# Four transformer layers on one core: the residual of two FFNs added by TensorE, layer norm read from PSUM, and GpSimd's weight work behind the layer norm's output

## The chip, the cores and the metric

The kernel runs on the 8 cores of one Trainium2 chip. Each core has five engines with instruction queues of their own (TensorE or PE, VectorE or DVE, ScalarE or ACT, GpSimd or POOL, SyncE or SP), which wait for each other by semaphores. Every core runs the same program on its eighth of the batch, and no core talks to another. The metric is the device time in microseconds of the slowest core; lower is better.

## The reference

The input is x of 32 x 256 x 128, float32. Eight blocks follow each other, each of the form x = layernorm(x + block(x)), without gain or bias:

```python
x = ln(x + attn0(x))   # 16 heads, scores times a cosine matrix, probabilities plus their roll
x = ln(x + ffn0(x))    # silu(x w1) * (x w2) -> gelu(h1) -> gelu(h2) -> w3, ternary weights, 128 -> 512 -> 128
x = ln(x + attn1(x))   # 16 heads
x = ln(x + ffn1(x))    # low rank: gelu((x U1) V1 + b1) U2 V2 + b2, rank 32, width 512
x = ln(x + attn2(x))   # one head
x = ln(x + ffn2(x))    # mixture of 8 experts, top 2, silu gate, and a shared expert
x = ln(x + attn3(x))   # softmax over the 8 heads, not over the keys
x = ln(x + ffn3(x))    # mixture of 8 experts, top 2: z = (x W1)(x W2), g sigmoid(g) l, W3
```

## The kernel before

A core holds its four batch rows (1024 tokens) in SBUF for the whole run, as `xres`: 8 tiles of 128 tokens by 128 features. Most blocks take them in two steps (`STEPS`) of four tiles (`TPI`), that is 512 tokens. The layers are called a0, f0, a1, f1, a2, f2, a3, f3. For each engine the program writes out one list of instructions, layer by layer, and the order in this list is the order in which the engine runs them; a wait at its head holds all that is behind it. `W(s, name, i, per, n)` gives the count that a semaphore has when step i of the layer has done n of its `per` events. Counts of `x_done` and `bn` run on through all layers.

The end of a step. TensorE writes the block's output into a bank of PSUM and signals `out_full`. In f0 and f1 the bank is 4, and `add_out` (L2026, its add is L2030) has VectorE add x to it into the SBUF tile `r`. `layer_norm` (L1895) then takes statistics of `r` (bn_stats, L1898, then bn_aggr, L1902), waits for GpSimd's `inverse_std` (L598: add epsilon, raise to -1/2), and writes the new x with four tensor_scalar instructions (L1907), each of which counts up `x_done`. `turn_x` (TensorE, L1167) waits for `x_done` of the step that it transposes; ScalarE copies the transposed x out of bank 5.

Many fp32 products are done in three fp32r products of an upper and a lower part. The upper parts of weights are rounded copies by ScalarE (`split_upper`, L747), the lower parts are differences. GpSimd makes most of these (`lower_part`, L628), up to 4.5 us each, from two SBUF tensors into a third. GpSimd's list for each layer begins with `start`, a wait for the first `bn` of the last step before it: that is the moment at which the last layer norm of the layer before begins. Behind it stand memsets of the value tiles (a1: L638, a3: L658), the spread of the query and key weights (`spread`, in f0 and f1), and lower parts of weights (in a2: 0 to 2 of the MoE weights; in f2: the other five; in f3: two of the last FFN's). In a3 two more lower parts follow the first step's `inverse_std`.

The start of f2: VectorE routes (`pick`, L2157 to L2178, 13 operations on 128x32 tiles) before the first product of the gated branch (L2229), for which TensorE waits.

a3: per step there are four units u (two batch rows times two key blocks). For each, VectorE takes the maximum over the heads and subtracts it (`maximum`: L2313, L2315), ScalarE takes the exponential (L1083), TensorE sums over heads (L1694), VectorE inverts the sum (L2322), and GpSimd multiplies the 128x2048 probabilities by it (L696, signalling `p_done`); of u = 3 VectorE does five heads (L2326) and GpSimd three. Then TensorE makes the context (L1709). While step 0 runs, VectorE also makes the lower parts of the next step's queries and keys (`lower_parts`, L2207, both tensors from SBUF). In step 0 `layer_norm` comes after `maximum(1, 0)` and before `maximum(1, 1)`.

The start of f3: VectorE's gates (L2368), their lower parts `z_lower` (L2372, two SBUF inputs), and one lower part of a weight, L2391, then gates again.

## Time and profile before

| | us |
|---|---|
| runs (3) | 782.8, 780.0, 780.53 |
| median | 780.53 |
| the profiled execution | 783.61 |
| its span, slowest core (5) | 781.8 |
| its spans, all cores | 770.6 to 781.8 |
| TensorE's granted clock, by core | 0.920 to 0.937 of full |

All views are of core 5 in the profiled execution. PE is a matmul, PEld a weight load; "idle before" is the time that the engine stood before an instruction, with what ended it. A row of the timeline merges equal neighbours (xcount), so its time may hold short gaps. A matmul of fp32 by fp32 shows as two records, a transpose as one.

### The profile page before, as it was taken

What the parts mean: (1) busy time and instruction counts of PE and PEld (TensorE: products, weight loads), DVE (VectorE), ACT (ScalarE), POOL (GpSimd) and SP (SyncE); (2) the same over time, 40 slices, a digit from 0 to 9 for tenths busy, and PEclk for the clock granted to TensorE, in tenths of its full rate; (3) what the DMA queues carried; (4) which work ended last, traced back from release to release, by engine and by line L of the source; (5) the groups of instructions that cost most, each with busy time, mean ns of one, the idle gap of its engine ahead of it and who ended that gap; (6) DMA issues with size and microseconds to landing.
All of it is one profiled execution on the core that took longest, in us unless ns stands there. A gap on an engine that the chain in (4) does not pass through costs nothing.

```text
span 781.8 us, 10418 instructions; the slowest of 8 cores (770.6 to 781.8 us)
## 1 busy us (share of the span) xinstructions
PE 665.7 (85%) x3724; PEld 476.3 (61%) x3724; DVE 512.8 (66%) x934; ACT 387.2 (50%) x621; POOL 231.2 (30%) x186
## 2 busy tenths in 40 slices
PE   5799989997999974767999999595465999999995
PEld 3566547785666423535775776363353888878884
DVE  4887744325688334387657657897966866687664
ACT  4587785532777543434554555672241433343330
POOL 3156640001000033163663664153685000000000
PEclk9999999997799797698999999798797899999998
DMA  2221000000000080000000000920000000000000
GB/s 62 69 84 31 21 2 1 1 0 1 2 2 3 2 234 2 0 1 0 1 1 0 1 1 7 319 54 1 0 1 0 1 1 1 1 14 1 1 1 13
DMA packets 23493, 18.34 MB, mean 23 GB/s; under 512 B 3801, under 2 KB 22162, under 8 KB 23442
## 3 DMA queue, kind: packets, MB, share of 16 engines
q1 hardware_dynamic: 23442, 17.68, 8.0%
q8 instruction: 30, 0.49, 0.3%
q14 instruction: 21, 0.17, 0.1%
HBM read 17.02 MB, written 0.52 MB: 22 GB/s over the span
## 4 chain that ended last, share of the span: by engine, by line
PE 65%; DVE 18%; ACT 6%; issue 6%; SPq 3%; DMA 1%; POOL 1%; POOLq 0%; DVEq 0%; ACTq 0%
PE banks L1340 15%; PE banks L1373 6%; PE banks L1777 5%; PE banks L1788 5%; PE banks L1615 4%; PE banks L1197 4%; DVE xres L1907 4%; PE banks L1250 4%; PE banks L1797 3%; PE banks L1209 3%; PE banks L1233 2%; SPq L459 2%; DVE neg_max L1954 2%; PE banks L1694 2%; DVE mid L2315 2%
## 5 line engine op out<-in xcount | busy, mean ns | idle before, releaser
L1340 PE MATMUL banks<-xTr,early_r 128*128 128x512 f32 (+1 forms) x368 | 107.9, 413 | 6.8 <-DVE early L2229 6.8
L1954 DVE TENSOR_REDUCE neg_max<-banks 128x4 f32<-128x1024 f32 x64 | 78.3, 1223 | 29.4 <-PE banks L1209 22.7
L690 POOL TENSOR_TENSOR early<-early 128x512 f32<-128x512 f32 (+1 forms) x48 | 71.4, 1513 | 55.4 <-DVE early L2229 43.7
L1340 PEld LDWEIGHTS banks<-xTr,early_r 128*128 128x128 f32 (+1 forms) x368 | 68.5, 191 | 29.1 <-DVE early L2229 7.2
L601 POOL TENSOR_TENSOR rstd<-mv,epsc 128x4 f32<-128x4 f32 x12 | 2.4, 198 | 260.6 <-DVE mv L1902 260.6
L776 ACT ACTIVATE early<-banks 128x1024 f32<-128x1024 f32 x64 | 64.8, 1013 | 5.9 <-PE banks L1233 5.6
L2236 DVE TENSOR_TENSOR early_r<-early,wg_upper 128x512 fp32r<-128x512 f32 (+2 forms) x52 | 43.5, 843 | 35.5 <-ACT wg_upper L1012 35.5
L1197 PE MATMUL banks<-xT,aug 128*128 128x256 f32 x192 | 57.5, 430 | 3.4 <-ACT xT L740 1.9
L1107 ACT ACTIVATE mid<-banks,early 128x512 f32<-128x512 f32 x32 | 22.0, 688 | 74.7 <-PE banks L1340 71.2
L1907 DVE TENSOR_SCALAR xres<-r,mv,rstd 128x128 f32<-128x128 f32 x48 | 44.6, 1007 | 11.2 <-POOL rstd L603 11.2
L1340 PE MATMUL banks<-xTr,w_upper 128*128 128x512 f32 x128 | 43.9, 426 | 7.1 <-DVE mid L2368 6.4
L1209 PE MATMUL banks<-k_p,q_p 64*128 64x256 f32 (+1 forms) x256 | 35.1, 354 | 13.4 <-DVE neg_max L1954 10.7
L696 POOL TENSOR_TENSOR mid<-mid 128x2048 f32<-128x2048 f32 (+1 forms) x8 | 33.4, 4177 | 38.5 <-DVE mid L2322 38.4
L1197 PEld LDWEIGHTS banks<-xT,aug 128*128 128x128 f32 x192 | 37.2, 213 | 11.0 <-ACT xT L740 2.3
L1209 PEld LDWEIGHTS banks<-k_p,q_p 64*128 64x128 f32 (+1 forms) x256 | 21.3, 203 | 35.2 <-issue 16.0
L1373 PE MATMUL banks<-early_r,w_upper 128*128 128x512 f32 x128 | 41.7, 400 | 0.1
L1694 PE MATMUL banks<-mid,ident 128*128 128x256 f32 x128 | 34.4, 429 | 7.4 <-ACT mid L1083 7.3
L2229 DVE TENSOR_TENSOR early<-banks,early 128x512 f32<-128x512 f32 (+2 forms) x52 | 35.5, 683 | 5.9 <-PE banks L1340 5.8
L1003 ACT ACTIVATE early<-banks 128x512 f32<-128x512 f32 (+2 forms) x52 | 31.1, 597 | 13.1 <-PE banks L1340 10.7
L1694 PEld LDWEIGHTS banks<-mid,ident 128*128 128x128 f32 x128 | 27.5, 219 | 15.0 <-ACT mid L1083 9.6
L1250 PE MATMUL banks<-early 128*32 128x256 f32 x512 | 36.5, 405 | 0.0
L609 POOL TENSOR_TENSOR rstd<-mv,epsc 128x2 f32<-128x2 f32 x8 | 1.7, 214 | 117.3 <-DVE mv L1983 117.3
(268 smaller groups left out, 1547.9 us busy)
## 6 DMA issues: line engine op xcount, KB each, us to landing
early<-in_L_ffn_h_wT SPq DMA_DIRECT2D x8, 256.0 KB, 3.1
early<-in_L_ffn_W SPq DMA_DIRECT2D x2, 1024.0 KB
early<-in_L_ffn_Wg SPq DMA_DIRECT2D x2, 1024.0 KB
early<-in_L_ffn_Wl SPq DMA_DIRECT2D x2, 1024.0 KB
mid<-in_L_ffn_Wg SPq DMA_DIRECT2D x1, 1408.0 KB, 9.4
mid<-in_L_ffn_Wu SPq DMA_DIRECT2D x1, 1408.0 KB, 13.1
mid<-in_L_ffn_Wd SPq DMA_DIRECT2D x2, 512.0 KB, 14.6
early<-in_L_ffn_W SPq DMA_DIRECT2D x2, 512.0 KB
```

Source lines behind the costliest of these rows:

```text
L690: pool.tensor_tensor(h, h, share2[0:n, j % 2, :], op=ALU.mult).then_inc(s["scaled"], 1)
L776: act.activation(pT[g % 2][:, 4 * pair:4 * pair + 4, :], banks[:, 0:2, :].rearrange("p b (k q) -> p (b k) q", k=2), ACT.Exp, scale=float(H ...
L1197: ins = pe.matmul(bk[:, j_ * S:(j_ + 1) * S], aug[:, j_, col, :], xT[:, o:o + S], start=True, stop=True)
L1209: ins = pe.matmul(bank[2 + m][:, q * S:(q + 1) * S], q_p[rows_, col, o + q * P:o + (q + 1) * P], k_p[rows_, col, o:o + S], start=True, sto ...
L1250: ins = pe.matmul(bank[4][32 * hh:32 * hh + 32, 0:S], vh[:, b % 2 * 2 + k, HU * j + hh, :], pT[g % 2][:, 2 * hh + k, :], start=(k == 0), s ...
L1340: ins = pe.matmul(to, w[a], x[:, b, :], start=(k == 0), stop=(k == 2))
L1373: ins = pe.matmul(bank[c][:, :], w[a][:, k, c * P:(c + 1) * P], h[part][:, k, :], start=((part, k, a) == (0, 0, 0)), stop=((part, k) == OR ...
L1694: ins = pe.matmul(bank[6 + u % 2][:, 0:S], ident[:, :], e3[u][:, h, :], start=(h == 0), stop=(h == HEADS3 - 1))
L1777: ins = pe.matmul(bank[2 + c][:, :], WGr[a][f][:, e, c * P:(c + 1) * P], z3r[e % 2][:, b, f, :], start=(f == 0 and n == 0), stop=(f == 1 a ...
L1907: dve.tensor_scalar(xs_of(i, t, 1), r[:, t:t + 1, :], mv[:, t, 0:1], rstd[:, 1, t:t + 1], ALU.subtract, ALU.mult).then_inc(s["x_done"], 1)
L1954: dve.tensor_reduce(neg_max[:, g % 2, :, 2 * pair:2 * pair + 2].rearrange("p q b -> p b q"), banks[:, 2:4, :].rearrange("p b (q n) -> p b ...
L2236: dve.tensor_tensor(h2r[1][b][0:n, c, :], h2[b][0:n, c, :], h2r[0][b][0:n, c, :].bitcast(F32), ALU.subtract)\
```

## The change

In f0 and f1 TensorE adds the residual: for each of the four tiles a matmul of `ident` by `xres` into bank 4 before the block's own products. `add_out` and its semaphore `resid` go; `layer_norm` gets its source as an argument and reads bank 4. Since the bank is now read until the new x is written, its next writers wait for `x_done` instead of `resid`: the output matmuls of f0 and f1, and in a2 the third projection of step 0.

GpSimd's list for each layer now begins with a wait for `x_done` of all steps before (not for the first `bn` of the last one), and the two lower parts in a3 after step 0 wait for that step's `x_done`. GpSimd's products of 2048 columns in a3 are issued as two of 1024, with `p_done` on the second. In a3 `maximum(1, 1)` is moved into the layer norm of step 0, between the statistics and the wait for the inverse deviation.

```diff
@@ -629,7 +629,8 @@ gpsimd
         for l in LAYERS:
             s = sems[l]
-            start(pool, l)
+            if l != LAYERS[0]:
+                pool.wait_ge(common["x_done"], s["steps before"] * TPI)
@@ -693,6 +694,10 @@ gpsimd, step, a3
                     for u in range(4):
                         pool.wait_ge(*W(s, "rec", i, 4, u + 1))
                         h = OWN3 if u == 3 else 0
+                        if not h:
+                            pool.tensor_tensor(e3[u][:, 0:HEADS3 // 2, :], e3[u][:, 0:HEADS3 // 2, :], rden3[:, u % 2, :]
+                                               .rearrange("p (a n) -> p a n", a=1).broadcast_to([P, HEADS3 // 2, S]), op=ALU.mult)
+                            h = HEADS3 // 2
                         pool.tensor_tensor(e3[u][:, h:HEADS3, :], e3[u][:, h:HEADS3, :], rden3[:, u % 2, :]
...
@@ -710,6 +715,7 @@ gpsimd
                 if i == STEPS - 2 and l == "a3":
+                    pool.wait_ge(*W(s, "x_done", i, TPI, TPI))
                     lower_part(l, 0)
                     lower_part(l, 1)
@@ -1380,13 +1386,14 @@ tensor, ffn0
                 pe.wait_ge(*W(s, "a_evac", i, 12, 4 + 12))
-                pe.wait_ge(*W(s, "resid", i, 1, 1))
+                pe.wait_ge(*W(s, "x_done", i, TPI, 0))
                 pe.wait_ge(setup_done, PAIRS + 5)
                 for t in range(TPI):
+                    pe.matmul(bank[4][:, t * P:(t + 1) * P], ident[:, :], xres[:, i * TPI + t, :], start=True, stop=False)
                     for k in range(4):
                         ins = pe.matmul(bank[4][:, t * P:(t + 1) * P], hC[:, k, t * P:(t + 1) * P], w3s[:, k, :],
-                                        start=(k == 0), stop=(k == 3))
+                                        start=False, stop=(k == 3))
@@ -1420,9 +1427,11 @@ tensor, ffn1, widen
                 pe.wait_ge(s["a_evac"], (2, 4)[i])
-                pe.wait_ge(*W(s, "resid", i, 1, 1))
+                pe.wait_ge(*W(s, "x_done", i, TPI, 0))
...
+                for t in range(TPI):
+                    pe.matmul(bank[4][:, t * P:(t + 1) * P], ident[:, :], xres[:, i * TPI + t, :], start=False, stop=False)
@@ -1457,6 +1466,8 @@ tensor, attn2, project
                 else:
+                    if i == 0:
+                        pe.wait_ge(common["x_done"], s["steps before"] * TPI)
                     for t in range(TPI):
@@ -1892,10 +1901,10 @@ vector
-        def layer_norm(s, i, meanwhile=None):
+        def layer_norm(s, i, meanwhile=None, src=r):
             for t in range(TPI):
-                dve.bn_stats(stats[:, t, :], r[:, t, :]).then_inc(s["bn"], 1)
+                dve.bn_stats(stats[:, t, :], src[:, t, :]).then_inc(s["bn"], 1)
...
-                dve.tensor_scalar(xs_of(i, t, 1), r[:, t:t + 1, :], mv[:, t, 0:1], rstd[:, 1, t:t + 1],
+                dve.tensor_scalar(xs_of(i, t, 1), src[:, t:t + 1, :], mv[:, t, 0:1], rstd[:, 1, t:t + 1],
                                   ALU.subtract, ALU.mult).then_inc(s["x_done"], 1)
@@ -2023,13 +2032,7 @@ vector
-        def add_out(s, i, src):
-
-            dve.wait_ge(*W(s, "out_full", i, 1, 1))
-            dve.wait_ge(*W(s, "x_done", i, TPI, 0))
-            dve.tensor_tensor(r[:, :, :], src[:, :].rearrange("p (t c) -> p t c", t=TPI), xs_of(i, 0, TPI), ALU.add)\
-                .then_inc(s["resid"], 1)
-            dve.wait_ge(*W(s, "resid", i, 1, 2))
+        out_x = bank[4].rearrange("p (t c) -> p t c", t=TPI)
@@ -2055,7 +2058,8 @@ vector, ffn0
                 if i:
-                    layer_norm(s, i - 1)
+                    dve.wait_ge(*W(s, "out_full", 0, 1, 1))
+                    layer_norm(s, 0, None, out_x)
@@ -2066,8 +2070,8 @@
-                add_out(s, i, bank[4])
-            layer_norm(s, STEPS - 1, ahead)
+            dve.wait_ge(*W(s, "out_full", STEPS - 1, 1, 1))
+            layer_norm(s, STEPS - 1, ahead, out_x)
@@ -2075,8 +2079,8 @@ vector, ffn1
             for i in range(STEPS):
-                add_out(s, i, bank[4])
-                layer_norm(s, i)
+                dve.wait_ge(*W(s, "out_full", i, 1, 1))
+                layer_norm(s, i, None, out_x)
@@ -2339,7 +2343,7 @@ vector, attn3
                 for u in range(4):
-                    if u < 3:
+                    if u < 3 and (i, u) != (1, 0):
                         maximum(i, u + 1)
@@ -2353,7 +2357,7 @@
                 dve.wait_ge(*W(s, "resid", i, 2, 4 + 2))
-                layer_norm(s, i)
+                layer_norm(s, i, (lambda: maximum(1, 1)) if more else None)
```

In the program's head the semaphore `resid` is dropped from f0 and f1, and two increments with it.

## Rows read from the trace of the kernel before

**Rows 1.** The page: head, busy us, and L1907's group (busy us, mean ns).

```profile
span 781.8 us, 10418 instructions; the slowest of 8 cores (770.6 to 781.8 us)
...
PE 665.7 (85%) x3724; PEld 476.3 (61%) x3724; DVE 512.8 (66%) x934; ACT 387.2 (50%) x621; POOL 231.2 (30%) x186
...
L1907 DVE TENSOR_SCALAR xres<-r,mv,rstd 128x128 f32<-128x128 f32 x48 | 44.6, 1007 | 11.2 <-POOL rstd L603 11.2
```

**Rows 2.** The view of line 1907 alone: duration ns min/median/max, first and last start.

```profile
L1907 DVE TENSOR_SCALAR xres<-r,mv,rstd x48: 328/340/7405, 158.6 to 778.7; 128x128 f32<-128x128 f32 x48
```

**Rows 3.** Timeline, f1 to a2: start us, us, engine, line [idle before <-releaser].

```profile
283.66 0.66 PE L1167 MATMUL banks<-ident,xres 128*128 128x128 f32 x4 [0.69 <-DVE xres L1989]
...
295.72 1.36 ACT L747 CAST early_r<-mid 128x1408 fp32r<-128x1408 f32 x1 [5.35 <-DMA mid<-in_L_ffn_gate_w]
...
299.62 2.08 PE L1427 MATMUL banks<-v,early 128*128 128x128 f32 x8
...
301.74 0.69 DVE L2030 TENSOR_TENSOR r<-banks,xres 128x512 f32<-128x512 f32 x1 [12.51 <-PE banks L1427]
...
305.08 6.26 POOL L628 TENSOR_TENSOR early_r<-mid,early_r 128x1408 fp32r<-128x1408 f32 x2
...
305.15 6.79 DVE L1907 TENSOR_SCALAR xres<-r,mv,rstd 128x128 f32<-128x128 f32 x4 [1.40 <-POOL rstd L603]
...
307.40 1.13 PE L1470 MATMUL banks<-early 128*128 128x256 f32 x4 [1.23 <-ACT early L944]
...
311.99 1.12 PE L1167 MATMUL banks<-ident,xres 128*128 128x128 f32 x4 [3.46 <-DVE xres L1907]
...
313.63 0.48 ACT L953 ACTIVATE early<-banks,early 128x256 f32<-128x256 f32 x1
```

**Rows 4.** Timeline, end of attention 2 and start of the MoE FFN.

```profile
344.09 8.31 DVE L1907 TENSOR_SCALAR xres<-r,mv,rstd 128x128 f32<-128x128 f32 x4 [1.40 <-POOL rstd L603]
...
344.85 6.95 POOL L628 TENSOR_TENSOR mid_r<-mid,w_upper 128x1024 fp32r<-128x1024 f32 x3
...
352.32 0.18 DVE L2167 COPY rt<-banks 128x32 f32<-128x32 f32 x1
...
355.07 0.69 DVE L2229 TENSOR_TENSOR early<-banks,early 128x512 f32<-128x512 f32 x1
...
355.82 1.65 PE L1340 MATMUL banks<-xTr,early_r 128*128 128x512 f32 x3 [6.78 <-DVE early L2229]
```

**Rows 5.** Timeline, a3, step 0: a GpSimd product beside VectorE's lower part.

```profile
525.38 4.52 POOL L696 TENSOR_TENSOR mid<-mid 128x2048 f32<-128x2048 f32 x1 [2.95 <-DVE mid L2322]
...
525.57 4.88 DVE L2207 SCALAR_TENSOR_TENSOR q<-aug,rows,early 128x512 fp32r<-128x512 f32 x1 [0.27 <-ACT early L990]
```

**Rows 6.** Timeline, start of attention 3: the cleared value tiles and their first reader.

```profile
488.86 1.84 POOL L658 MEMSET early<- 128x1024 f32 x2
...
495.65 0.68 DVE L2305 TENSOR_TENSOR early<-banks,bv 128x512 f32<-128x512 f32 x1
```

**Rows 7.** Timeline, a3: GpSimd after step 0, and the end of step 1.

```profile
546.11 8.96 POOL L628 TENSOR_TENSOR early_r<-early,w_upper 128x2048 fp32r<-128x2048 f32 x2
...
583.09 3.11 POOL L696 TENSOR_TENSOR mid<-mid 128x768 f32<-128x768 f32 x1 [2.98 <-DVE mid L2322]
...
586.25 3.50 PE L1709 MATMUL banks<-mid,early 128*32 128x256 f32 x32 [1.38 <-POOL mid L696]
```

**Rows 8.** Timeline, end of attention 3 and start of the last FFN.

```profile
594.30 9.55 DVE L1907 TENSOR_SCALAR xres<-r,mv,rstd 128x128 f32<-128x128 f32 x4 [1.40 <-POOL rstd L603]
...
604.56 1.22 PE L1340 MATMUL banks<-xTr,w_upper 128*128 128x512 f32 x2 [6.40 <-DVE mid L2368]
...
606.46 2.28 DVE L2391 TENSOR_TENSOR early_r<-early,q 128x2048 fp32r<-128x2048 f32 x1
```

**Rows 9.** Timeline, first FFN, step 1: the output matmuls (16, two records each).

```profile
176.67 3.84 PE L1388 MATMUL banks<-early 128*128 128x128 f32 x32 [0.34 <-ACT early L881]
```

**Rows 10.** Windows view, 296 to 302 us; PEclk (share of full) is 0.50.

```profile
296.00:302.00 6.00, 4.38 (x13) 2.88 (x14) 0.26 (x1) 1.57 (x2) 0.00 (x0) 0.50 0.00 0
```

More of the change, by code:

```diff
@@ L329, in build @@
                "pv_full", "pv_evac", "rec", "rstd_ready", "zeroed", "ones"],
-        "f0": ["a_full", "a_evac", "v_full", "v_evac", "out_full", "resid", "w_upper", "w_lower", "x_upper", "x_lower",
+        "f0": ["a_full", "a_evac", "v_full", "v_evac", "out_full", "w_upper", "w_lower", "x_upper", "x_lower",
                "h_upper", "h_lower"],
-        "f1": ["a_full", "a_evac", "h_full", "h_evac", "out_full", "resid"],
+        "f1": ["a_full", "a_evac", "h_full", "h_evac", "out_full"],
         "a2": ["a_full", "a_evac", "s_full", "max_done", "exp_done", "rec", "t_full", "t_evac", "c_full", "c_evac",
@@ L1850, in _ @@
         dve.sem_inc(sems["f0"]["v_evac"], 2)
-        dve.sem_inc(sems["f0"]["resid"], 1)
-        dve.sem_inc(sems["f1"]["resid"], 1)
         dve.sem_inc(sems["a2"]["t_evac"], 2)
```

## The prediction

> **What bounds the kernel now.** First the page. TensorE is busy 665.7 of 781.8 us, VectorE 512.8, GpSimd 231.2 [rows 1]: most of the span is TensorE's own work, and an edit on another engine pays only where TensorE waits for it. One group stands out. The last step of layer norm (L1907, 48 instructions) takes 44.6 us, mean 1007 ns [rows 1], yet its median is 340 ns and its longest 7405 ns [rows 2]. At 340 ns each the 48 would take 16.3, so some 28 us is standing still, all in a few instructions.
>
> The timeline shows which. At the end of the low-rank FFN four of them take 6.79 where GpSimd splits weights (L628) for 6.26 [rows 3]; at the end of the next attention 8.31 beside GpSimd's 6.95 [rows 4]; in the middle of the last attention beside 8.96 [rows 7]; at its end 9.55 [rows 8]. Four undisturbed ones take 4 x 0.34 less their overlap, 1.1. VectorE stands while GpSimd holds something both need. The excess is 5.7, 7.2, 8.4 and 8.4 us. Those 29.7 us are what putting GpSimd behind `x_done` aims at. How much comes home depends on who is next in each place, so I take the places in order of time.
>
> **First FFN, step 0.** Four 128-column fp32 matmuls with `ident` are added to 16 of the same shape, which take 3.84 [rows 9]: 0.96 us. TensorE runs on without a gap here, so nothing hides them: **+0.96**. The removed add (0.69, L2030, as in [rows 3]) was VectorE's, off the path.
>
> **First FFN, step 1.** Again +0.96 on TensorE, -0.69 on VectorE. The projections of the next attention come 0.96 later, and ScalarE's scaling after them, for which VectorE waits before this layer norm ends; GpSimd's memset beside the last step goes away. Bounds 0 and +1.0, I take **+0.4**. The reader of PSUM is priced like the reader of SBUF (bounds +-0.1 us for a layer norm).
>
> **Low-rank FFN, step 0.** `widen(0)` now waits for the attention's last output, the one that releases `turn_x` (L1167) at 283.66 [rows 3], where it used to run before it; `turn_x` and the second step are queued behind its three groups of matmuls of 0.85 to 0.96 us, so they come some 2.5 us later. GpSimd's spread of the query and key weights also moves behind that output, so this step's inverse deviation is about 1 us late. Both are covered: ScalarE's next weight split waits for a DMA until 295.72 [rows 3], with 2 us to spare after my shift. **0**; it would cost up to 2.5 if the weights landed that much earlier.
>
> **Low-rank FFN, step 1, and the start of attention 2.** Here TensorE runs at half its clock, 0.50 of 2.4 GHz [rows 10], so four more matmuls cost as L1427's four, 2.08, and not 0.96; the add's 0.69 comes off behind them. From the end of `widen` (301.70) the first scores start at 307.40, held by projections and ScalarE, not by the layer norm; the first exponential comes at 313.63, 11.9 after `widen` [rows 3]. It waited for the maxima and for TensorE's transposes of the next x at 311.99, both behind L1907. Without the block `x_done` is there 3.9 after `widen`. The new wait ahead of `project(0, 2)`, behind which the scores are queued, is then over before ScalarE's keys allow the scores, 5.7 after `widen`. Scores, maximum and transposes take 2.2 more: exponential 7.9 after. 11.9 - 7.9 = 4.0 won, 2.0 paid: **-2.0**. If the clock stays at 2.4 GHz through `widen` (TensorE now works longer before it) it is -4.5; if the clock of the following slow stretch recovers too, another 2 to 3.
>
> **Attention 2 to MoE FFN.** L1907 gives back 7.2. Then comes routing: 13 tiny VectorE operations, 2.75 us from L2167 to L2229 [rows 4], the first use of the freed engine; TensorE waits for L2229, idle 6.78. Eight of the 13 read two SBUF tensors. GpSimd now starts its five splits (7.8 us) exactly there. L2207, also with two SBUF inputs, took 4.88 instead of 0.74 beside GpSimd's L696, ending just after it [rows 5]. So the block moves from L1907 into routing. One VectorE operation passing per GpSimd instruction gives L2229 at 355.0, none passing until GpSimd is done gives 355.4; it was 355.07. **0**, bounds -6.8 (not blocked: TensorE's whole wait) and +0.4.
>
> The Trainium skill ("SBUF — State Buffer", Who interferes with whom) says that a VectorE instruction with two SBUF inputs contends with a GpSimd instruction that reads SBUF, and that one with at most one SBUF input outside the two-port modes does not. By that rule the routing operations are blocked whatever their size, which speaks against this part of the change; no row shows such small ones beside GpSimd. By the rule the term is 0, without it -6.8.
>
> **Start of attention 3.** GpSimd clears the value tiles (1.84) at 488.86, long before VectorE's L2305 needs them at 495.65 [rows 6]. Behind `x_done` (495.74) they end near 497.7, and L2305 with the maxima behind it waits: **+2.0**, bounds +1.0 and +2.0 (later it could be only if the two memsets grew).
>
> **Halved products.** Two halves should take about 2.35 each against 4.52. In step 0 the first `lower_parts` operation of u = 3 (the one in [rows 5]) passes between the halves, but its sister is blocked by the second half; for u = 0 and 1 GpSimd ends about 0.2 later beside L2207. **+0.4**, bounds -0.6 and +1.
>
> **Attention 3, step 1.** Now: layer norm ends at 555.7 and only then comes `maximum(1, 1)`. After: `maximum(1, 1)` (4.5) runs while GpSimd makes the inverse deviation; x is done at about 550.5. VectorE, ScalarE and TensorE are 10 us ahead, but GpSimd starts its splits at 550.5, not 546.11. Its queue: 8.96 [rows 7], product 0 4.7, split 4.55, products 1 and 2 9.4 = 578.1, then the last product beside VectorE's L2326, 3.1: 581.3. It ended at 586.20, and TensorE's L1709 waited for it [rows 7]. GpSimd's queue is the new bound: **-4.9**, bounds -2 and -8.
>
> **Last FFN.** L1907 gives back 8.4, and TensorE's wait of 6.40 before 604.56 goes [rows 8]. But `z_lower` (L2372 twice) and L2391 (2.28) read two SBUF tensors, and two of GpSimd's splits, 4.5 each as in [rows 7], now run beside them from 595.4 to 604.5. With one passing at the boundary, `z_lower` is done at 605.4 instead of 606.5, and L2391 at 607.7 instead of 608.74. TensorE leads for a while, then waits for banks that VectorE frees. **-1.5**, bounds -0.5 and -7.
>
> **Sum.** 0.96 + 0.4 + 0 - 2.0 + 0 + 2.0 + 0.4 - 4.9 - 1.5 = -4.6. The profiled execution took 783.6 (span 781.8 and 1.8 around it), which gives 779.0. The runs' median, 780.53, lies 3.1 below it: **775.9 us**. A measurement of this kernel can tell about 0.5%, 3.9 us, from no change.
>
> **Rivals.** (a) *Operations that small are not blocked, and larger ones pass quickly.* For: every routing row is 0.16 to 0.19 us, none seen stalled. Against: none was seen beside GpSimd. MoE start -6.8, last FFN -7 instead of -1.5: 780.5 - 4.6 - 6.8 - 5.5 = 763.6. Chance 0.20. (b) *The blocks only move.* If VectorE never passes between GpSimd's instructions and attention 3 wins only 2: -4.6 + 0.4 + 1.0 + 2.9 = -0.3, so 780.2. For: one L1907 stood 7.4 us through four GpSimd instructions [rows 2, 4]. Against: attention 3's queue is a plain sum of rows. Chance 0.17. (c) *Slower: half a product costs more than half.* A 768-column product took 3.11 [rows 7], nearer to 2048's than its share. I read that as L2326's contention, but if a half costs 3.1 as well, six halves in step 1 add 4.4 to GpSimd's binding queue, and in step 0 the second halves run into L2207 three times, 4.7 more: 780.5 - 4.6 + 9.1 = 785.0. It decides from about 2.8 per half on. Chance 0.12. (d) That the change does not do what it says (L1907 still blocked) would need GpSimd's work elsewhere to overlap it; only the MoE layer's inner products do. Counted in (b).
>
> **Chances.** The forecast 0.51, between 771 and 779 by itself (775.9 is just past the 0.5% mark, so a part of it counts as no change). Range 764 to 782: down to (a), up past (b), leaving half of (a) and most of (c) outside. Faster by over 0.5%: 0.20 + about 0.38 = 0.58. Within: 0.13 + 0.16 = 0.30. Slower: 0.12.
>
> **What would show it.** Four L1907 at 1.1 us in all four places; the routing between L2167 and L2229 stretched from 2.75 to nearly 10 us (right) or still 2.75 (rival a); L2305 about 2 us behind L1907; GpSimd without a gap from `x_done` of attention 3, step 0, to the last L696, and TensorE's L1709 waiting for it; `z_lower` of the last FFN blocked. L696 halves near 2.35 (right) or 3.1 (rival c). I am wrong if the clock's slow stretches move by more than the sum: each costs 2 to 5 us, and the slowest of eight cores sets the time.

## The result, and the profile after

The changed kernel runs in 0.9888 of the time of the kernel before, 95% interval [0.9853, 0.9923]: 780.0 to 783.5 us before, 771.4 to 774.3 after, some 8.8 us apart. Executions in which the cores of one half of the chip ran at a lower granted clock, three of six after and one of six before, are left out here and in all comparisons below. The forecast was 4.6 us faster. The sign was right, the size about half.

```profile
span 769.6 us, 10479 instructions; the slowest of 8 cores (765.9 to 769.6 us)
...
PE 666.5 (87%) x3756; PEld 477.3 (62%) x3756; DVE 494.6 (64%) x930; ACT 387.1 (50%) x621; POOL 233.4 (30%) x192
```

This is the head of the page after and its busy time. Against [rows 1] VectorE is busy 18.2 us less, TensorE 0.8 more. The line of the layer norm's last step is now L1916, and it no longer appears among the costly groups. Its own view (duration ns min/median/max, first and last start) shows why, and shows a split that [rows 2] could not:

```profile
L1916 DVE TENSOR_SCALAR xres<-r,mv,rstd x32: 334/342/1351, 326.9 to 766.5; 128x128 f32<-128x128 f32 x32
L1916 DVE TENSOR_SCALAR xres<-banks,mv,rstd x16: 398/402/411, 157.7 to 304.1; 128x128 f32<-128x128 f32 x16
```

The longest of 48 was 7405 ns and is 1351. The 16 that read PSUM take 402 ns instead of 342.

The slowest core alone says little here, since in each execution some cores meet more half-clock time than others. So I took, on each of the eight cores of the two profiled executions, the times of the same instructions (first or last record of a line) and averaged the stages over the cores. Each stage below is so the mean of eight cores in one execution. Us, after less before, beside the term of the prediction:

| stage, from one mark to the next | before | after | difference | forecast |
|---|---|---|---|---|
| first FFN, first to last output matmul | 36.4 | 37.9 | +1.5 | +1.4 |
| attention 1, to its last output | 97.6 | 98.8 | +1.2 | 0 |
| low-rank FFN, to the last matmul of `widen` | 18.6 | 20.0 | +1.4 | } |
| to attention 2's first exponential | 12.2 | 7.6 | -4.6 | } -2.0 |
| rest of attention 2 | 25.2 | 21.6 | -3.7 | } |
| MoE FFN, to the first turned shares | 17.7 | 17.6 | -0.1 | 0 |
| rest of the MoE FFN | 128.0 | 127.3 | -0.7 | 0 |
| to attention 3's first sum with the bias (L2305, now L2309) | 10.4 | 12.6 | +2.2 | +2.0 |
| attention 3, step 0, in two stages | 42.3 | 43.6 | +1.3 | +0.4 |
| attention 3, step 1, to the last context product | 51.4 | 46.3 | -5.2 | -4.9 |
| last FFN, to `bias_out` (L1811) | 38.9 | 38.2 | -0.7 | -1.5 |

They sum to -7.4, and with -0.5 ahead of the first mark to -7.9; behind the last mark the rest of the last FFN takes 153.7 us in both. Over the three executions of the changed kernel and the 41 of the kernel before that were measured beside the experiments below, the mean over the cores is 775.6 us before and 769.1 after: -6.5. A single execution of the kernel before lies between 773.6 and 778.2 on this mean, so differences of about 1 us between kernels are not told apart by it. The slowest core falls by 9.1, 780.2 to 771.1, because the cores lie closer together in these three executions (2.0 us between the mean and the slowest, 4.6 before). So 2.6 of these 9.1 us is spread between cores, not work.

Attention 1's +1.2 is not put down to the change. The run "Whole products" below has the same instructions up to there and took 97.2 us for this stage, the changed kernel 98.8, and the half-clock time in it is 8.5 to 15.4 us from core to core in one execution.

**Low-rank FFN to attention 2.** Timeline of the changed kernel, core 4:

```profile
297.33 1.12 PE L1431 MATMUL banks<-b,ones_r 1*128 1x512 f32 x2 [0.69 <-ACT early L914]
298.38 1.16 PE L1434 MATMUL banks<-xres,ident 128*128 128x128 f32 x8
299.37 1.06 PE L1436 MATMUL banks<-v,early 128*128 128x128 f32 x8
...
303.17 1.36 DVE L1916 TENSOR_SCALAR xres<-banks,mv,rstd 128x128 f32<-128x128 f32 x4 [1.40 <-POOL rstd L603]
...
304.62 6.29 POOL L628 TENSOR_TENSOR early_r<-mid,early_r 128x1408 fp32r<-128x1408 f32 x2 [1.48 <-DVE xres L1916]
...
307.80 0.48 ACT L959 ACTIVATE early<-banks,early 128x256 f32<-128x256 f32 x1
```

The residual costs 1.16 us for four (L1434), not 2.08: the clock is full here, on all eight cores. The exponential comes 7.4 us after `widen` (307.80 less 300.43, the end of L1436), where [rows 3] had 11.9. The windows view (us; busy of PE, PEld, DVE, ACT, POOL; PEclk; DMA share; GB/s) shows the clock on this core and, below, what followed the blocked layer norm on the core of [rows 10] before:

```profile
296.00:302.00 6.00, 4.54 (x26) 2.84 (x24) 1.27 (x9) 2.37 (x4) 0.14 (x1) 1.00 0.00 0
...
308.00:314.00 6.00, 3.68 (x14) 1.88 (x14) 1.93 (x5) 2.59 (x9) 2.91 (x1) 1.00 0.00 0
```

```profile
308.00:314.00 6.00, 1.65 (x7) 0.84 (x5) 4.60 (x6) 0.85 (x3) 3.34 (x2) 0.63 0.00 0
314.00:320.00 6.00, 4.53 (x10) 2.47 (x10) 1.70 (x4) 1.80 (x7) 0.00 (x0) 0.50 0.00 0
320.00:326.00 6.00, 4.75 (x15) 3.18 (x16) 1.53 (x4) 1.14 (x3) 0.00 (x0) 0.50 0.00 0
```

Before, TensorE stood through most of the blocked layer norm (1.65 us busy of 6), and the granted clock fell to 0.50, the 1.2 GHz level, for the next twelve. After, it stays at 2.4 GHz. A window's length times (1 - PEclk) is the full-clock time it lacks; from the end of attention 1 to the end of attention 2 that is 9.8 us on the mean core before and 3.0 after. In the rest of attention 2 alone it is 5.1 before and 0.0 after.

The half clock of [rows 10] is another stretch, ahead of the blocked layer norm. Before (first line, core 5) TensorE had stood 6.16 us until ScalarE was ready for `widen` of step 1. After (core 4) it stands 3.10 us ahead of step 0's `widen`, which now waits for attention 1's `x_done`, and the half clock comes there:

```profile
297.62 2.07 PE L1424 MATMUL banks<-b,ones_r 1*128 1x512 f32 x2 [6.16 <-ACT early L908]
```

```profile
283.21 2.04 PE L1431 MATMUL banks<-b,ones_r 1*128 1x512 f32 x2 [3.10 <-DVE xres L1998]
285.18 2.08 PE L1434 MATMUL banks<-xres,ident 128*128 128x128 f32 x8
```

This holds on every core: the wait ahead of step 0's `widen` is 0.52 us before and 3.10 after, the one ahead of step 1's 1.88 to 6.16 before and 0.69 to 0.94 after. Step 0's four residual matmuls take 2.08 us on six cores and about 1.25 on two.

**Start of the MoE FFN.** The block moved, as forecast, and into one tiny operation:

```profile
335.08 0.86 POOL L628 TENSOR_TENSOR mid_r<-mid,wg_upper 128x128 fp32r<-128x128 f32 x2 [1.23 <-DVE xres L1916]
335.62 7.28 DVE L2163 TENSOR_TENSOR rt<-rt,pref 128x32 f32<-128x32 f32 x1
335.90 6.94 POOL L628 TENSOR_TENSOR mid_r<-mid,w_upper 128x1024 fp32r<-128x1024 f32 x3
...
345.56 1.65 PE L1346 MATMUL banks<-xTr,early_r 128*128 128x512 f32 x3 [6.73 <-DVE early L2233]
```

TensorE's wait is 6.73, it was 6.78 [rows 4]. **Start of attention 3.** The sum with the bias waits for the memsets, now behind `x_done`:

```profile
485.17 1.84 POOL L659 MEMSET early<- 128x1024 f32 x2 [6.88 <-DVE xres L1916]
...
487.21 0.69 DVE L2309 TENSOR_TENSOR early<-banks,bv 128x512 f32<-128x512 f32 x1 [2.10 <-POOL early L659]
```

**Attention 3.** Step 0, where each half lets one of VectorE's operations through and blocks the next (in [rows 5] one of 4.88 and a free one), then the way into step 1:

```profile
517.98 2.36 POOL L698 TENSOR_TENSOR mid<-mid 128x1024 f32<-128x1024 f32 x1 [2.96 <-DVE mid L2326]
518.03 2.86 DVE L2211 SCALAR_TENSOR_TENSOR q<-aug,rows,early 128x512 fp32r<-128x512 f32 x1
...
520.81 2.82 DVE L2211 SCALAR_TENSOR_TENSOR k<-aug,rows,early 128x512 fp32r<-128x512 f32 x1
...
537.34 0.87 DVE L1907 BATCH_NORM_STATS2 stats<-r 128x6 f32<-128x128 f32 x4
538.54 2.26 DVE L2317 TENSOR_REDUCE max<-banks 128x256 f32<-128x2048 f32 x1
543.05 1.10 DVE L1916 TENSOR_SCALAR xres<-r,mv,rstd 128x128 f32<-128x128 f32 x4
544.23 9.03 POOL L628 TENSOR_TENSOR early_r<-early,w_upper 128x2048 fp32r<-128x2048 f32 x2 [4.24 <-DVE xres L1916]
...
569.21 5.39 POOL L701 TENSOR_TENSOR mid<-mid 128x1024 f32<-128x1024 f32 x2
574.65 3.64 PE L1720 MATMUL banks<-mid,early 128*32 128x256 f32 x32 [1.31 <-POOL mid L701]
```

The layer norm's last step takes 1.10, and GpSimd then works without a gap to the end of its last product, for which TensorE waits. But it starts 6.9 us after the layer norm's first statistic, having waited 4.24 for `x_done`: the maximum now stands ahead of the layer norm's last step.

**Last FFN.** Two splits beside the pair of subtractions, and TensorE behind them:

```profile
584.49 4.62 POOL L628 TENSOR_TENSOR early_r<-early,wg_upper 128x2048 fp32r<-128x2048 f32 x1 [1.23 <-DVE xres L1916]
...
588.01 6.57 DVE L2376 TENSOR_TENSOR mid_r<-mid,mid_r 128x512 fp32r<-128x512 f32 x2
589.08 4.94 POOL L628 TENSOR_TENSOR early_r<-early,k 128x2048 fp32r<-128x2048 f32 x1
594.63 1.22 PE L1788 MATMUL banks<-mid_r,wg_upper 128*128 128x512 f32 x2 [4.64 <-DVE mid_r L2376]
```

### The profile page after: what moved, and what is told of

Its sections match the earlier page's. It is cut to its first block, busy times and chain, and to the rows that moved or that the text cites. A ratio compares the mean times of both kernels' runs of the same rounds, so it can differ in the third digit from the quotient of the medians.

```text
span 769.6 us, 10479 instructions; the slowest of 8 cores (765.9 to 769.6 us)
## 1 busy us (share of the span) xinstructions
PE 666.5 (87%) x3756; PEld 477.3 (62%) x3756; DVE 494.6 (64%) x930; ACT 387.1 (50%) x621; POOL 233.4 (30%) x192
## 4 chain that ended last, share of the span: by engine, by line
PE 66%; DVE 16%; ACT 6%; POOL 5%; issue 5%; DMA 0%; SPq 0%; POOLq 0%; DVEq 0%; ACTq 0%
PE banks L1346 14%; PE banks L1379 6%; PE banks L1788 5%; PE banks L1799 5%; PE banks L1626 5%; PE banks L1203 4%; PE banks L1256 4%; PE banks L1808 4%; PE banks L1215 3%; PE banks L1239 2%; POOL early_r L628 2%; ACT early L782 2%; DVE neg_max L1963 2%; DVE max L2317 1%; POOL mid L701 1%
## 5 line engine op out<-in xcount | busy, mean ns | idle before, releaser
L1963 DVE TENSOR_REDUCE neg_max<-banks 128x4 f32<-128x1024 f32 x64 | 78.3, 1223 | 29.9 <-PE banks L1215 21.5
L1113 ACT ACTIVATE mid<-banks,early 128x512 f32<-128x512 f32 x32 | 22.0, 688 | 74.5 <-PE banks L1346 69.7
L1203 PEld LDWEIGHTS banks<-xT,aug 128*128 128x128 f32 x192 | 36.6, 210 | 10.4 <-ACT xT L746 2.4
L1705 PE MATMUL banks<-mid,ident 128*128 128x256 f32 x128 | 30.9, 396 | 6.3 <-ACT mid L1089 6.3
L1239 PE MATMUL banks<-q_p,k_p 64*128 64x256 f32 (+1 forms) x256 | 31.2, 322 | 4.6 <-ACT early L782 4.0
L2388 DVE SCALAR_TENSOR_TENSOR mid<-banks,early,mid 128x512 f32<-128x512 f32 x32 | 24.0, 751 | 14.8 <-PE banks L1799 12.6
L1124 ACT ACTIVATE mid<-banks,early 128x512 f32<-128x512 f32 x32 | 21.9, 687 | 23.1 <-PE banks L1788 23.1
```

The lines of the kernel that those rows point to most:

```text
L1203: ins = pe.matmul(bk[:, j_ * S:(j_ + 1) * S], aug[:, j_, col, :], xT[:, o:o + S], start=True, stop=True)
L1239: ins = pe.matmul(bank[m][:, half * S:(half + 1) * S], k_p[rows_, col, o + half * P:o + (half + 1) * P], q_p[rows_, col, o:o + S], start=T ...
L1963: dve.tensor_reduce(neg_max[:, g % 2, :, 2 * pair:2 * pair + 2].rearrange("p q b -> p b q"), banks[:, 2:4, :].rearrange("p b (q n) -> p b ...
```

## The experiments

Each is the changed kernel with one edit unless it says otherwise. "Mean" is the mean over the cores of all executions compared, less the 775.6 us of the kernel before; the changed kernel's own is -6.5. Two to ten executions stand behind each mean. Stages are of the profiled execution, against the kernel before unless the text says otherwise, and a view is of one of its cores.

**Residual alone.** GpSimd's list, the products and the maximum as before.

```diff
-            if l != LAYERS[0]:
-                pool.wait_ge(common["x_done"], s["steps before"] * TPI)
+            start(pool, l)
...
-                    pool.wait_ge(*W(s, "x_done", i, TPI, TPI))
                     lower_part(l, 0)
```

> The part on TensorE and PSUM alone: residual by TensorE in the two FFNs, layer norm from bank 4, with GpSimd's lists, its whole products and the place of maximum(1, 1) as in the kernel before. Theory: the two parts of the change are separable, and GpSimd's instructions do not hold a VectorE instruction whose tensor comes from PSUM. Then the last step of layer norm at the end of the low-rank FFN takes about 1.4 us beside GpSimd's L628 without any wait for x_done, the start of attention 2 wins what the full change won there (4 to 8 us with the clock), the first FFN costs 1.5, and the three places whose source is r in SBUF (end of attention 2, attention 3 step 0, end of attention 3) stay at 8 to 9.5 us. Total about 6 us under before, ratio 0.990 to 0.995. Rival: the block comes from the write into SBUF or from being at work at the same time, whatever the source: then 6.8 us at that place as before, and the kernel is 1.5 to 3 us slower than before (ratio 1.002 to 1.004).

0.9931 [0.9907, 0.9956], mean -4.2. The view of the layer norm's line (L1910 here) and the timeline at the end of the low-rank FFN, core 5:

```profile
L1910 DVE TENSOR_SCALAR xres<-r,mv,rstd x32: 332/341/7392, 329.2 to 770.7; 128x128 f32<-128x128 f32 x32
L1910 DVE TENSOR_SCALAR xres<-banks,mv,rstd x16: 401/402/410, 162.7 to 306.5; 128x128 f32<-128x128 f32 x16
```

```profile
299.55 6.28 POOL L628 TENSOR_TENSOR early_r<-mid,early_r 128x1408 fp32r<-128x1408 f32 x2
299.62 1.37 DVE L1910 TENSOR_SCALAR xres<-banks,mv,rstd 128x128 f32<-128x128 f32 x4 [1.40 <-POOL rstd L603]
```

The layer norm runs at full speed in the middle of GpSimd's 6.28 us. Those that read SBUF are still blocked, up to 7392 ns; those that read PSUM never are. I had not thought of this when I made the forecast. The stages from the low-rank FFN through attention 2 give +1.6, -4.5 and -3.7, as in the full change; attention 3 gives nothing. So in that place either part of the change is enough.

**Waits alone.** The kernel before with GpSimd's two waits for `x_done` and nothing else.

```diff
-            start(pool, l)
+            if l != LAYERS[0]:
+                pool.wait_ge(common["x_done"], s["steps before"] * TPI)
...
+                    pool.wait_ge(*W(s, "x_done", i, TPI, TPI))
                     lower_part(l, 0)
```

> The kernel before with GpSimd's waits alone (each layer's list and the two lower parts in attention 3 behind x_done), residual by VectorE, products whole, maximum(1, 1) after the layer norm. Theory: the whole gain is these waits; the other parts cost. Start of attention 2: 4 to 8 less (with the clock), MoE start 0 (the block moves into routing), start of attention 3 +2, attention 3 step 1: x is done 3.0 us sooner than in the full change, so GpSimd's queue, the bound, ends 3 us sooner too, last FFN -0.6. Ratio to before 0.981 to 0.987, that is below the full change's 0.989. Rival: the place of maximum(1, 1) matters, because VectorE and ScalarE bind in step 1: then step 1 ends 2 to 4 us later than in the full change. Second rival: the clock rises in attention 2 only thanks to TensorE's added matmuls: then attention 2 wins only 4 us at its start and nothing after.

0.9815 [0.9791, 0.9838], mean -15.6: more than the whole change. Low-rank FFN -1.1, to the exponential -3.5, rest of attention 2 -3.4, attention 3 step 1 -8.5, and the first FFN unchanged. The changed kernel, with its other parts, is 9.1 us behind it on the mean core. By the stages 1.5 stand in the first FFN, 2.5 in the low-rank FFN, 3.8 in attention 3, and attention 2 gives 1.4 of it back: some 6.4 us. The other 2.7 stand in attention 1, with its half-clock time (8.7 against 13.7 us), and are not put down to the change: the first combination below has the same instructions up to there as this kernel and took 98.1 us for the stage, this one 96.1.

**Maximum back.** `maximum(1, 1)` behind the layer norm again.

```diff
-                    if u < 3 and (i, u) != (1, 0):
+                    if u < 3:
...
-                layer_norm(s, i, (lambda: maximum(1, 1)) if more else None)
+                layer_norm(s, i)
```

> The full change with maximum(1, 1) back behind the layer norm of step 0. Theory: GpSimd's queue binds step 1 of attention 3 from x_done on, so it starts 3.0 us sooner (x done 3.8 us after the statistics begin, not 6.8) and the last context (L1720 in the full change) comes 3.0 us sooner; ratio to before about 0.985, 3 us under the full change. Rival: VectorE's chain binds: maximum(1, 1) then ends about 1.1 us later and everything in step 1 with it, 1 to 3 us slower than the full change.

0.9869 [0.9849, 0.9889], mean -9.8. The ratio's interval overlaps the change's, but the stages are plain: attention 3 step 1 -8.0 instead of -5.2, nothing else moved.

```profile
538.79 0.87 DVE L1907 BATCH_NORM_STATS2 stats<-r 128x6 f32<-128x128 f32 x4
...
542.67 9.00 POOL L628 TENSOR_TENSOR early_r<-early,w_upper 128x2048 fp32r<-128x2048 f32 x2 [1.23 <-DVE xres L1916]
```

GpSimd's list starts 3.9 us after the first statistic instead of 6.9, and the step ends 2.8 us earlier. GpSimd's queue is the bound of this step, so what it waits at the start is paid at the end.

**Low-rank residual by VectorE.**

```diff
-                    pe.matmul(bank[4][:, t * P:(t + 1) * P], ident[:, :], xres[:, i * TPI + t, :], start=False, stop=False)
...
                 dve.wait_ge(*W(s, "out_full", i, 1, 1))
-                layer_norm(s, i, None, out_x)
+                dve.tensor_tensor(r[:, :, :], out_x, xs_of(i, 0, TPI), ALU.add).then_inc(s["resid"], 1)
+                dve.wait_ge(*W(s, "resid", i, 1, 1))
+                layer_norm(s, i)
```

> The full change, but in the low-rank FFN VectorE adds the residual again (no ident matmuls there, an add of 0.69 and layer norm from r in SBUF, GpSimd still behind x_done). Theory for the clock: what keeps TensorE at 2.4 GHz through attention 2 is the 4 us shorter wait behind the layer norm, not the eight more matmul records per step. Then widen is 1.0 shorter, the add costs 0.7, and the total is within 1 us of the full change. Rival: the added TensorE work ahead of that wait keeps the clock up; without it the stretch runs at 1.2 GHz as before and the kernel is 3 to 6 us slower than the full change (ratio to before 0.993 to 0.997).

0.9942 [0.9921, 0.9963], mean -4.1, 2.4 us behind the change. The low-rank FFN lost 7.7 us of full clock where the change loses 3.0, and took 2.2 us more than before (the change 1.4). One core's windows:

```profile
296.00:302.00 6.00, 5.33 (x11) 1.07 (x9) 0.00 (x0) 3.18 (x5) 0.00 (x0) 0.50 0.00 0
302.00:308.00 6.00, 5.23 (x16) 3.68 (x16) 2.43 (x12) 3.04 (x3) 1.21 (x2) 0.50 0.00 0
```

For the low-rank FFN this fits the rival, that the added matmuls bring the clock back, though the loss on the mean core is below its 3 to 6 us. Both kernels have the wait of 3.10 us ahead of step 0's `widen`, and the half clock follows it. In the change the clock is full again at step 1's `widen` on all eight cores (1.06 us for L1436), here it is still 0.50 on five of eight (2.07 for L1434). The kernel with the waits alone can't decide it: it has neither the added matmuls nor that wait, and lost 4.4 us from the end of attention 1 to the end of attention 2, against 9.8 before. No other run takes only these matmuls away, so it stays at that. Attention 2 doesn't need them: its rest took 21.5 to 22.4 us, with at most 0.7 us of full clock lost, in the changed kernel and in all twelve of these runs, none of which blocks the low-rank FFN's last layer norm; before it took 25.2 and lost 5.1.

**Clearing early.** GpSimd's memsets of attention 3 go ahead of its wait.

```diff
+            if l == "a3":
+                start(pool, l)
+                for v in v3:
+                    pool.memset(v, 0.0).then_inc(s["zeroed"], 1)
             if l != LAYERS[0]:
                 pool.wait_ge(common["x_done"], s["steps before"] * TPI)
```

> The changed kernel with GpSimd's clearing of the value tiles for attention 3 put back ahead of its wait for x_done. Theory (the first sum with the bias waits for the clearing, 485.17 to 487.0 in the changed kernel, and everything of attention 3 hangs on it): the way from the MoE FFN's last output to that first sum shrinks by 2.2 us, to the 10.4 of the kernel before, and the end comes about 2 us earlier, ratio 0.986. Rival (GpSimd is late for the products instead, so that the clearing's time only moves): the sum comes 2 us earlier, but the first context product of attention 3 at the same time as before the edit; the end moves by less than 0.5 us.

0.9883 [0.9854, 0.9911], mean -8.8. The stage takes 10.4 again, 2.2 less, and nothing takes it back: the mean is 2.3 better than the change's. The ratio hides it, since the slowest core stands 4.0 us above the mean here and 2.0 in the change.

**Parts behind routing.**

```diff
             if l == "f2":
+                pool.wait_ge(s["shares"], 2)
                 for n in range(3, len(SPLIT["a2"])):
```

> The changed kernel with GpSimd's five weight parts at the start of the MoE FFN held back until the routing's shares are there. Theory (the block moved from the layer norm into the routing): the 13 tiny operations between the logits and the shares take 2.75 us instead of nearly 10, TensorE's wait of 6.73 for them all but goes, and from x_done of attention 2 to the first turned shares it is 5 to 7 us shorter; the five parts, 7.8 us, then end some 5 us before TensorE's first product with lowered down weights wants them, so the end is 4 to 7 us earlier, ratio 0.980 to 0.984. Rival 1 (the operations are slow for another reason): the routing stays near 10 us. Rival 2 (the parts come too late, and TensorE waits for them in its first down product, or VectorE's two-input operations of the expert loop are blocked instead): routing 2.75, but the stage as a whole wins less than 2 us.

0.9911 [0.9888, 0.9935], mean -8.6. Against the changed kernel the stage to the first turned shares falls from 17.6 to 10.6 us, and the rest of the MoE FFN rises by 5.6. The routing is free (0.19 each), and the next operation with two SBUF inputs is not:

```profile
341.54 8.82 DVE L2241 TENSOR_TENSOR early_r<-early,wg_upper 48x512 fp32r<-48x512 f32 x1
341.60 6.98 POOL L628 TENSOR_TENSOR mid_r<-mid,w_upper 128x1024 fp32r<-128x1024 f32 x3
...
350.41 0.79 PE L1627 MATMUL banks<-wg_upper 48*128 48x512 f32 x1 [5.74 <-DVE early_r L2241]
```

Rival 2 holds: this is the third place for the same block, and 1.4 us of the 4 to 7 expected are won.

**One part before the layer norm.**

```diff
             if l == "f3":
-                lower_part("a3", 3)
                 lower_part("a3", 5)
...
+                if l == "a3" and i + 1 == STEPS:
+                    lower_part(l, 3)
                 if l != "f2" or i + 1 == STEPS:
                     inverse_std(s, i)
```

> The changed kernel with one of GpSimd's two parts at the start of the last FFN made before the last inverse deviation of attention 3, in GpSimd's gap of some 7 us ahead of it. Theory (the subtraction of z in the last FFN is blocked by both parts, one after the other): only one part is left beside it, the subtraction pair takes 2 to 4 us less than the 6.57 it took, and the last FFN's third product group comes 3 to 4 us earlier; ratio 0.984 to 0.986. Rival (the part takes GpSimd's time ahead of the inverse deviation, or its upper half is not there yet): the layer norm comes 1 to 4 us later and the end is the same or later.

0.9876 [0.9841, 0.9912], mean -10.5. The last FFN's first gate product comes 4.4 us earlier than in the change; the subtraction pair takes 2.98 instead of 6.57.

```profile
573.29 4.98 POOL L628 TENSOR_TENSOR early_r<-early,wg_upper 128x2048 fp32r<-128x2048 f32 x1
...
585.14 2.98 DVE L2377 TENSOR_TENSOR mid_r<-mid,mid_r 128x512 fp32r<-128x512 f32 x2
```

**Whole products.**

```diff
-                        if not h:
-                            pool.tensor_tensor(e3[u][:, 0:HEADS3 // 2, :], e3[u][:, 0:HEADS3 // 2, :], rden3[:, u % 2, :]
-                                               .rearrange("p (a n) -> p a n", a=1).broadcast_to([P, HEADS3 // 2, S]), op=ALU.mult)
-                            h = HEADS3 // 2
```

> The changed kernel with GpSimd's products of attention 3 in one piece again. Theory: two halves (2.36 and 2.38 us) cost GpSimd's binding queue 0.2 us per product over the whole one's 4.5, so step 1 ends 0.6 us earlier and step 0 the same within 0.5; in step 0 the last two-input operation beside the product of u = 3 waits 4.9 us again instead of 2.9, but the next one is free, so that nothing follows. End 0.3 to 0.9 us earlier, ratio within 0.002 of the changed kernel's 0.989. Rival (the gap between the halves lets VectorE through where TensorE waits for it): attention 3 step 0 becomes 1.5 to 2 us longer, ratio 0.991.

0.9914 [0.9881, 0.9946], mean -6.3. Both steps of attention 3 are as in the change, within 0.2 us (0.6 was expected in step 1): TensorE waits 3.28 for the operation behind the whole product, 3.35 behind the halves. The halves do nothing that these stages show; that the ratio is higher goes with the slowest core.

```profile
519.59 4.52 POOL L697 TENSOR_TENSOR mid<-mid 128x2048 f32<-128x2048 f32 x1 [2.96 <-DVE mid L2322]
519.77 4.88 DVE L2207 SCALAR_TENSOR_TENSOR q<-aug,rows,early 128x512 fp32r<-128x512 f32 x1 [0.27 <-ACT early L992]
...
525.47 2.76 PE L1716 MATMUL banks<-mid,early 128*32 128x256 f32 x32 [3.28 <-DVE k L2207]
```

**Routing through PSUM.** If what counts is where an operand lies, the block can be taken away without moving anything in time.

```diff
+            def rt_(n):
+                return bank[4][:, 32 * n:32 * n + 32].rearrange("p (t e) -> p t e", e=8) if mixed and n in (0, 1, 5, 7) else rt[:, n, :, :]
+
+            def rs_(n):
+                return bank[4][:, 256 + 4 * n:260 + 4 * n] if mixed and n in (2, 6, 7) else rs[:, n, :]
...
-                link(dve.tensor_tensor(rt[:, 5, :, :], rt[:, 1, :, :], pref[:, :, :], ALU.mult))
+                link(dve.tensor_tensor(rt_(5), rt_(1), pref[:, :, :], ALU.mult))
```

> The changed kernel with the small tiles of the MoE layer's first routing divided between SBUF and a bank of PSUM that is free then, so that each of its operations reads at most one tensor from SBUF, and its copies do not go from SBUF to SBUF. GpSimd's five parts stay where they are, beside the routing. Theory (what blocks these operations is the read of two SBUF tensors beside GpSimd's read of SBUF): none stands, the 13 operations between the logits and VectorE's L2233 take 3 to 4 us instead of nearly 10, and the way from the end of attention 2 to the first turned shares shrinks by 5 to 7 us. The first subtraction of an activation's halves behind them reads two SBUF tensors and stands until GpSimd's parts end, some 3 us; so the stage as a whole wins 3 to 6 us, ratio 0.981 to 0.985. Rival (any operation that touches SBUF stands beside GpSimd, or the operations' number and the small size do it): the routing stays near 10 us, ratio 0.989.

Mean -13.0, 6.5 better than the change, more than the 3 to 6 expected; the ratio is only 0.9881 [0.9857, 0.9905], since here the slowest core stands 6.7 us above the mean. The routing runs undisturbed through the middle of GpSimd's 7.04 us, 2.8 us from its first copy at 334.23 to L2244, and the first operation with two SBUF inputs behind it stands 3.15:

```profile
335.22 7.04 POOL L628 TENSOR_TENSOR mid_r<-mid,w_upper 128x1024 fp32r<-128x1024 f32 x3
...
337.04 0.69 DVE L2244 TENSOR_TENSOR early<-banks,early 128x512 f32<-128x512 f32 x1
...
339.65 3.15 DVE L2251 TENSOR_TENSOR early_r<-early,wg_upper 128x512 fp32r<-128x512 f32 x1
```

**Norms from PSUM.** The residual-alone kernel, where in addition the sums ahead of these layer norms go to PSUM.

```diff
-                dve.tensor_tensor(r[:, :, :], bank[4][:, :].rearrange("p (t c) -> p t c", t=TPI), r[:, :, :], ALU.add)\
-                    .then_inc(s["resid"], 1)
+                dve.tensor_tensor(out2, out2, r[:, :, :], ALU.add).then_inc(s["resid"], 1)
...
+            out3 = [bank[5].rearrange("p (t c) -> p t c", t=TPI)] + [r] * (STEPS - 1)
```

> The kernel with TensorE's residuals and GpSimd's list as before (the run with the residual alone), and in addition the sums ahead of the layer norm written to PSUM, in attention 2 in place in its output's bank, in step 0 of attention 3 in a free bank, so that these layer norms read PSUM as those of the two FFNs do. GpSimd's weight parts stand beside them as in the kernel before. Theory (the last step of a layer norm is blocked only when it goes from SBUF to SBUF): four of them take about 1.4 us at the end of the low-rank FFN, of attention 2 and in the middle of attention 3, and 9.5 only at the end of attention 3, which still reads SBUF. Attention 3 step 1 then ends 8 to 9 us earlier than in the kernel before; behind attention 2 the block moves into the routing, so that nothing is won there; ratio 0.981 to 0.984. Rival (GpSimd blocks the write to SBUF, whatever is read): 8 to 9 us in both new places, ratio 0.993 as with the residual alone.

0.9797 [0.9777, 0.9818], mean -15.2, with GpSimd's list exactly as in the kernel before. Attention 3 step 1 gives -9.7. The view of the norm's line:

```profile
L1910 DVE TENSOR_SCALAR xres<-banks,mv,rstd x28: 402/402/412, 161.1 to 539.0; 128x128 f32<-128x128 f32 x28
L1910 DVE TENSOR_SCALAR xres<-r,mv,rstd x20: 333/341/4583, 429.8 to 760.5; 128x128 f32<-128x128 f32 x20
```

28 read PSUM with a longest of 412 ns, three groups of four of them beside GpSimd's splits. Of the 20 that read SBUF, those at the end of attention 3 are still blocked.

**Combination.** The waits-alone kernel with the early clearing, the early part and the routing through PSUM; their diffs stand above.

> The version that should beat both kernels: GpSimd's waits alone (no work moved to TensorE, products whole, maximum where it was), with the clearing ahead of the wait, one part of the last FFN ahead of attention 3's last inverse deviation, and the routing's tiles divided between SBUF and PSUM. If the gains add: 0.9815 x 781 = 766.6, less 2.2 (clearing), less 4.5 (part), less 3 to 6 (routing): 754 to 757, ratio 0.965 to 0.969. Rival (the gains overlap, or TensorE's clock gives back what denser work wins): half of the further gain, 0.974.

0.9672 [0.9645, 0.9698], mean -26.8: the gains add, stage by stage. Routing -6.6, start of attention 3 0, step 1 -8.9, last FFN -5.2. The means of the single runs would add to 28.4 us.

**Combination with norms from PSUM.** In addition attention 2's and attention 3's first norms read PSUM, and GpSimd's waits ahead of the MoE parts and in attention 3 go again; VectorE waits for `x_done` before the routing.

> The version with GpSimd's waits, early clearing, early part and mixed routing tiles, and in addition the layer norms of attention 2 and of attention 3's step 0 read from PSUM, so that GpSimd's waits ahead of the MoE layer's parts and in the middle of attention 3 can go again. Theory (a layer norm read from PSUM isn't blocked, so the waits there are worth nothing and cost their 1.1 us of GpSimd's time): the five parts of the MoE layer end 1.1 us earlier, and with them the first blocked subtraction of halves behind the routing; attention 3's step 1, where GpSimd's queue sets the end, is 0.8 to 1 us shorter. The mean over the cores falls by about 2 us, ratio 0.963 to 0.967. Rival (the norm's start and GpSimd's splits now compete again, or PSUM costs the norms what the waits cost GpSimd): within 0.5 us of the version without it, 0.967 to 0.970.

0.9657 [0.9629, 0.9684], mean -27.8. Attention 3 step 1 -9.8, rest of the MoE FFN -1.1: 1 us each better than the combination, of which the low-rank FFN and attention 2 give 1.0 back. The intervals overlap. On the mean core it is 1.0 us faster than the first combination against the common 775.6 us, and 2.1 us against the kernel before as measured beside each of the two (28.4 and 26.4 us faster). So the 2 us that I expected are neither shown nor excluded. Both beat both kernels.

## Why the prediction was right or wrong

**Steps that were right.** First FFN +1.36, measured +1.5, and 0.0 with the waits alone, which add no matmuls. The MoE FFN's block moves from the layer norm into routing: 0, measured -0.1, with TensorE's wait of 6.73; rival (a), that small operations pass, is out by the row of 7.28 us. Start of attention 3 +2.0, measured +2.2, and the early clearing gives exactly this back. Attention 3 step 1 -4.9, measured -5.2, GpSimd's queue the bound: with the maximum back its start moved by 3.0 us and the end by 2.8. By the Trainium skill ("SBUF — State Buffer", Who interferes with whom) operations with two SBUF inputs contend with a GpSimd instruction that reads SBUF; the routing in SBUF (7.28 us for one operation) and through PSUM (0.20 each) agree.

**Mis-sized: the low-rank FFN and the start of attention 2, -2.0.** The three stages give -6.9. Up to the last matmul of `widen` they give +1.4, where the sum had 0 for step 0 and +2.1 for step 1. The way to the exponential was forecast at 7.9 us and is 7.4. The rest of attention 2 won 3.7 us, for which the sum had nothing: I had named it only as the other case, -4.5 and "another 2 to 3", that is 6.5 to 7.5.

The term went wrong because I took a granted clock for a property of the place. The half clock of [rows 10] followed 6.16 us in which TensorE stood, and this wait shrinks to 0.69. The half clock in attention 2 followed TensorE's idle time behind the blocked norm, which the change takes away. Of the 5.1 us of full clock that it cost there, at most 0.7 are left in any kernel without that block, whether the waits or the reading of PSUM removed it. And step 0, for which I had 0 because all was covered, had a consequence that I had not seen: its `widen` waits 3.10 us instead of 0.52, the half clock moved there, and its residual matmuls paid the 2.08 us that I had booked for step 1. `turn_x` came 5.2 us later behind attention 1's last output (283.66 less 279.53 before, 288.75 less 279.40 after), not 2.5. On the two cores shown the wait for the weights still covered it. With the waits alone, without this, the low-rank FFN is 2.5 us shorter than in the change.

These three stages are 4.9 us better than forecast, the others together 1.6 worse, which leads from -4.6 to the -7.9 of the profiled execution. That the metric fell by 8.8 where the mean core fell by 6.5 is the smaller spread between cores. The forecast had no term for it. In the run with early clearing, which differs only in the place of two memsets, the slowest core stands 4.0 us above the mean again, so this part is luck.

**Smaller misses.** The last FFN was to give -1.5 and gave -0.7: its first gate product came 2.5 us earlier, and 1.8 of that was lost again by L1811; that TensorE would lead for a while and then wait was the step, the loss was larger than I put it. Step 0 of attention 3 took 1.3 more, forecast +0.4 for the halves; whole products leave it there, so the halves are 0 and the rest is not explained by them. In the kernel with the waits alone it is 0.8, so part comes with the waits. Rival (c) is out: a half takes 2.36 us, not 3.1. Rival (b), that the blocks only move, held in two of the four places, the MoE FFN and in part the last FFN.

**Not in the prediction at all.** That the reading side decides. "The reader of PSUM is priced like the reader of SBUF" missed twice: 402 ns instead of 342, and no blocking. So GpSimd's wait is not the only cause of the gain behind the low-rank FFN, since the residual part alone brings it as well. And I counted `maximum(1, 1)` only as cover for the inverse deviation. It costs 2.8 us there, since it delays `x_done`, on which the bound engine now waits.

## What to carry to other kernels

When VectorE stands beside GpSimd, look first at where its operands lie: one of two inputs in PSUM, or a copy-like operation whose source is in PSUM, takes the block away with nothing moved in time (7 us for the routing; the run with the norms from PSUM is 15 us under the kernel before, what the clock gives back included). A wait moves the block to the next VectorE operation with two SBUF inputs, if one stands beside GpSimd's work: from the layer norm into the routing nothing was won, in step 1 of attention 3, where none stood in the way, 8.5 us. So follow it there before you price it. And once an engine's queue is the bound, work that delays the signal it waits for is paid in full, however well it seems to fill a gap.

## What was unexpected of the hardware

At the start of the MoE FFN a blocked VectorE operation did not get in at the boundaries between GpSimd's instructions: one on 128x32 elements, 0.19 us alone, stood 7.28 us through four of them. At other places, as with the halves, one passed at each boundary. What decides it is not shown.

`tensor_scalar` on 128x128 fp32 took 342 ns from SBUF to SBUF and 402 from PSUM to SBUF. The Trainium skill ("VectorE: DVE Perf Modes", Mode 2×_2P — use both read ports for one tensor) describes a mode for operations such as `tensor_scalar` that streams one tensor through both of VectorE's read ports and needs it in SBUF. The rows agree: the faster form is the one that is blocked, the slower one never.

The granted clock was worth nearly as much as the block itself: 3.7 us in the rest of attention 2, behind the 4.6 us that the layer norm's block gave back. And a new wait of 3.10 us on TensorE moved the half clock from one step of the low-rank FFN to the other.
